# Writing out layer 1's loops over frames and chunks in a two-layer attention kernel

## The chip, the cores and the metric

The kernel runs on one core of one Trainium2 chip. The metric is the device time of one execution in microseconds; a run's figure is the median over its executions. A profiled execution gives, beside its own time, the span from its first to its last instruction.

## The reference

Two layers work on eight frames `x` of 128 channels and 96 x 96 positions. Layer 0 is an attention of each position over its neighbours in all frames and is not touched by the change. Layer 1, which is, treats each frame by itself:

```python
g_x = maxpool2(conv1x1(x, g_w, g_b)).reshape(b, CI, -1).transpose(0, 2, 1)
theta_x = conv1x1(x, theta_w, theta_b).reshape(b, CI, -1).transpose(0, 2, 1)
phi_x = maxpool2(conv1x1(x, phi_w, phi_b)).reshape(b, CI, -1)
attn = jax.nn.softmax(jnp.einsum('bqc,bck->bqk', theta_x, phi_x), axis=-1)
y = jnp.einsum('bqk,bkc->bqc', attn, g_x)
W_y = conv1x1(y as an image, W_w, W_b)
out = W_y * inv + (bn_beta - bn_mean * inv) + x     # inv = bn_gamma * rsqrt(bn_var + eps)
```

There are 9216 queries and, after the pooling, 2304 keys a frame, with 64 channels each.

## The kernel before

Each of the five engines has its own instruction stream, and they meet through semaphores only: an instruction increments one when it is done, and another waits until it has reached a value. The order on each engine is written by hand.

Layer 1 goes through a frame in 18 chunks (`CHUNKS`) of 512 queries, and through a chunk in 18 tiles (`KT`) of 128 keys. For each key tile TensorE makes scores with two matmuls (L1174, L1176) into `st_ps`; ScalarE takes the exponential into `probs` (L1339); GpSimd, or VectorE for every third tile, makes `probs_low`, what bfloat16 loses of `probs` (L1028); TensorE sums the values with eight matmuls a tile (L1191), four tiles later. Between these steps stand, at fixed tiles:

- for the next chunk, the row maxima: 20 matmuls `max_scores` (L1148) into the three buffers of `mx_ps`, each reduced on VectorE (`part_max`, L1439), put together, turned by TensorE (L1170) and laid into `q_mx` by ScalarE (L1320) and VectorE (L1449), which raises `maxrow_low`;
- for the chunk before, the end: VectorE divides (L1456 to L1465), TensorE turns `y_sb` (`turn_y`, L1199), ScalarE and VectorE make `y_hl` (L1325, L1471), TensorE multiplies by the output weights (`conv_out`, L1204 and L1205), ScalarE makes `z_sb` (L1330), GpSimd adds `x` (L1103) and SyncE stores;
- the query convolution two chunks ahead (`conv_q`, L1139);
- in chunks 3 to 14, the key and value convolution of the next frame, two matmul pairs a chunk (`conv_kv`, L1155, at tiles 14 and 16), pooled by VectorE (L1428). In every third of these chunks (u = 0) `conv_kv` also waits for `x_loaded`;
- in chunks 15 to 17, the next frame's keys and values are made ready (`next_keys`, `scale_v`, `turn_v`).

After the 18th chunk, `chunk.end` does what can't overlap: TensorE ends the values, ScalarE and VectorE make `k_hi` and `k_lo` (L1368, L1495) and the value tiles `v_t` (L1374, L1502, `v_ready`), and the last chunk is divided, turned and multiplied out.

The four computing engines run this through `chunk_loop` (L1031): a loop on the engine over the frames (L1035), in it three chunks written out, an inner loop over the four middle groups of three chunks (L1038), and three more chunks written out. The frame number is a register everywhere, so the value that a wait asks for and some addresses are computed in registers just before the waiting instruction:

```python
pe.wait_ge(mx_reduced, use + (1 - MX))     # use = b * FRAME_USES + ...
```

Such an instruction is of the engine's sequencer; the profile lists it as ALU_OP or FUSED_REGOPS, with a q behind the engine's name, and doesn't count it as busy. The helper `wait_apart` makes such values ahead of a wait that is known to have passed. SyncE has loops of its own for loads and stores, which the change leaves.

Of the kernel before, what the change touches and what calls it, by code (L numbers as in the profile page):

```python
# [29 lines left out]
QC = 512  # L30
UNROLL = 3
# [838 lines left out]
def layer1(nc, frames, x_dram, out_dram, g_w, g_b, theta_w, theta_b, phi_w, phi_b, W_w, W_b,  # L870
# [12 lines left out]
    CHUNKS = POS // QC  # L883
    GROUPS = CHUNKS // UNROLL
# [9 lines left out]
    KV_SLOTS = (14, 16)  # L894
# [15 lines left out]
    with ExitStack() as ctx:  # L910
        def sb(name, shape, dt=F32):
            return ctx.enter_context(nc.sbuf_tensor(name, shape, dt))

        def sem(name):
            return ctx.enter_context(nc.semaphore(name))

        x_sb = sb("x_sb", [P, 2, POS])
# [79 lines left out]
        stored = [sem(f"stored{u}") for u in range(UNROLL)]  # L997
# [9 lines left out]
        def parts_of(kt):  # L1007

            return range(min(kt, PART_SLOTS) * PARTS // PART_SLOTS, min(kt + 1, PART_SLOTS) * PARTS // PART_SLOTS)

        def uses_before(b, i, u):


            if isinstance(i, int):
                at = START_USES + i * PARTS + (NCONV if i >= UNROLL else 0)
                return b * FRAME_USES + at, at
            at = START_USES + UNROLL * (PARTS - USES) + u * USES
            return b * FRAME_USES + chunk_group[0] * (UNROLL * USES) + at, at

        chunk_group = [None]  # L1020

        def by_pool(kt):
            return kt % 3 < POOL_LOW
# [7 lines left out]
        def chunk_loop(eng, chunk):  # L1031


            chunk.start()
            with eng.Fori(0, frames) as b:  # L1035
                for u in range(UNROLL):
                    chunk(b, b * CHUNKS + u, u, u, u == 0, False)
                with eng.Fori(1, GROUPS - 1) as it:  # L1038
                    chunk_group[0] = it
                    for u in range(UNROLL):  # L1040
                        chunk(b, b * CHUNKS + it * UNROLL + u, it * UNROLL + u, u, False, False)
                for u in range(UNROLL):
                    i = CHUNKS - UNROLL + u
                    chunk(b, b * CHUNKS + i, i, u, False, i)
                chunk.end(b)

        block = ctx.enter_context(nc.Block())
# [45 lines left out]
        @block.gpsimd  # L1093
        def _(pool):
            pool.sem_inc(res_ready, CREDIT)
            for u in range(UNROLL):
                pool.sem_inc(stored[u], 16)

            def residual(b, g, i, u):
                pool.wait_ge(z_ready, g + 2)  # L1100
                pool.wait_ge(stored[u], (b * GROUPS + i // UNROLL + 1) * 16 if isinstance(i, int)
                             else (b * GROUPS + i[0] + 1) * 16)
                pool.tensor_tensor(res[:, u, :], z_sb[:, u, :],  # L1103
                                   x_sb[:, bass.ds(b % 2, 1), bass.ds(i * QC if isinstance(i, int)
                                                                      else i[0] * (UNROLL * QC) + i[1] * QC, QC)]
                                   .rearrange("p a n -> p (a n)"), ALU.add).then_inc(res_ready, 1)

            def chunk(b, g, i, u, first, last):
                before = (u + UNROLL - 1) % UNROLL
                for kt in range(KT):  # L1110
                    if by_pool(kt):
                        low_parts(pool, kt, g, low_pool)
                    if kt == 10 and not first:
                        residual(b, g - 1, chunk.before(i, u), before)

            def end(b):
                residual(b, (b + 1) * CHUNKS - 1, CHUNKS - 1, UNROLL - 1)

            def before(i, u):

                if isinstance(i, int):
                    return i - 1
                return (chunk_group[0] - 1, UNROLL - 1) if u == 0 else (chunk_group[0], u - 1)

            chunk.start, chunk.end, chunk.before = lambda: None, end, before
            chunk_loop(pool, chunk)

        @block.tensor
        def _(pe):
# [77 lines left out]
            def chunk(b, g, i, u, first, last):  # L1207
# [4 lines left out]
                for kt in range(KT):  # L1212
# [14 lines left out]
                    for part in parts_of(kt):  # L1227
                        max_scores((u + 1) % UNROLL, part, uses + used, at + used,
                                   k_next if i_st == CHUNKS - 1 else k_hi)
                        used += 1  # L1230
                    if not isinstance(i, int) and kt in KV_SLOTS:
                        if u == 0:
                            pe.wait_ge(x_loaded, (b + 2) * (16 * XLOADS))
                        n = u * len(KV_SLOTS) + KV_SLOTS.index(kt)
                        per_group = UNROLL * len(KV_SLOTS)
                        conv_kv((b + 1) % 2, (chunk_group[0] - 1) * (per_group * CONV) + n * CONV,
                                uses + used, at + used)
                        used += 1
# [57 lines left out]

            chunk.start, chunk.end = start, end
            chunk_loop(pe, chunk)

        @block.scalar  # L1300
# [102 lines left out]
        def _(dve):  # L1403
# [103 lines left out]
            def chunk(b, g, i, u, first, last):  # L1507
                i_st = None if isinstance(last, bool) else i
                uses, at = uses_before(b, i, u)
                used = 0  # L1510
                for kt in range(KT + 1):
                    if kt == LAG - 0 and not first:
                        divide(g - 1)
                    if kt > 0 and not by_pool(kt - 1):
                        low_parts(dve, kt - 1, g, low_dve)
                    if kt < KT:
                        for part in parts_of(kt):
                            reduce_max(part, uses + used, at + used)
                            used += 1
                    if kt == 8 and not first:  # L1520
                        low_y(g - 1)
                    if kt == 12:
                        low_q((u + 2) % UNROLL, g + 2)
                    if kt == 13:
                        finish_max(uses + PARTS)
                    if kt == 16:
                        low_max((u + 1) % UNROLL, g + 1)
                    if not isinstance(i, int) and kt in KV_SLOTS:
                        n = u * len(KV_SLOTS) + KV_SLOTS.index(kt)
                        per_group = UNROLL * len(KV_SLOTS)  # L1530
                        pool_kv((chunk_group[0] - 1) * (per_group * CONV // 4) + n * (CONV // 4), uses + used, at + used)
                        used += 1
                    if i_st == CHUNKS - 3 and kt == 14:
                        bias_v(uses + PARTS)
                    if i_st == CHUNKS - 3 and kt == 17:
                        bound_v(0, b + 2)
                    if i_st == CHUNKS - 2 and kt == 14:
                        bound_v(1, b + 2)
                    if i_st == CHUNKS - 2 and kt == 17:
                        factor_v(b + 2)  # L1540
# [95 lines left out]
```

## Time and profile before

| | |
|---|---|
| median of 3 runs | 5948.47 us (5945.62 to 5964.03) |
| profiled execution, its own time | 5972.37 us |
| its span | 5969.9 us |
| layer 1 in the span | from about 2520 us to the end |
| its frames | 433 us each |

Layer 0 and what stands ahead of it take the first 2.5 ms. Times in the rows are microseconds from the span's start unless marked ns. PE is TensorE's matmuls, PEld its weight loads, DVE VectorE, ACT ScalarE, POOL GpSimd, SP SyncE. A matmul's end is modelled in the profile; the starts are recorded.

### The profile page before, as it was taken

To read this page: it belongs to the slowest core of one execution; us is meant where nothing else is said; L and a number is where in the kernel's file an instruction comes from. 1 tells how busy PE (TensorE), PEld (TensorE's weight loads), DVE (VectorE), ACT (ScalarE), POOL (GpSimd) and SP (SyncE) were. 2 spreads that over 40 slices of the span, in tenths; PEclk is the share of its full clock that TensorE was granted. 3 is DMA by queue.
4 is the path that set the end of the run, shared out by engine and by line. 5 is a ranking of instruction groups with operands and counts; after the bars stand their busy time and mean duration, and the time that the engine had idled before them with its cause. 6 is when DMAs were issued, how large, how long until landed. Compare 5 with 4: busy or idle time off the path is not lost.

```text
span 5969.9 us, 216283 instructions
## 1 busy us (share of the span) xinstructions
PE 5486.2 (92%) x76678; PEld 3907.5 (65%) x77246; DVE 4750.5 (80%) x9870; ACT 3498.8 (59%) x6706; POOL 2930.9 (49%) x3129
## 2 busy tenths in 40 slices
PE   5989888989988989799999999999999999999999
PEld 3666666666666666466666666666666666666666
DVE  2667666666666666698899889899899889899888
ACT  1666566656666666355655655656656556556556
POOL 1334333334333334255555555555555556556555
PEclk8999999999999999799999999999999999999999
DMA  5544455444544444200100100100100100100000
GB/s 127 104 100 105 96 104 108 99 99 101 106 105 100 101 103 88 74 14 11 44 12 11 44 13 11 44 11 13 44 11 11 44 13 11 44 11 13 13 11 13
DMA packets 608096, 326.25 MB, mean 55 GB/s; under 512 B 571707, under 2 KB 573161, under 8 KB 602985
## 3 DMA queue, kind: packets, MB, share of 16 engines
q1 hardware_dynamic: 607273, 314.98, 22.4%
q8 instruction: 552, 9.04, 0.7%
q14 instruction: 271, 2.22, 0.1%
HBM read 206.63 MB, written 108.28 MB: 53 GB/s over the span
## 4 chain that ended last, share of the span: by engine, by line
PE 33%; DVE 17%; issue 8%; ACT 1%; DVEq 1%; DMA 0%; SPq 0%; ACTq 0%; POOL 0%; POOLq 0%
DVE part_max L1439 11%; PE o_ps L1191 9%; PE st_ps L1176 7%; PE mx_ps L1148 5%; PE st_ps L1174 4%; PE mx_ps L1155 2%; PE m_ps L1139 2%; DVE probs_low L1028 2%; DVE y_hl L1471 2%; PE m_ps L1204 1%; PE m_ps L1170 1%; DVE o_sb L1461 1%; DVE o_sb L1456 1%; PE m_ps L1205 1%; DVEq L1438 0%
## 5 line engine op out<-in xcount | busy, mean ns | idle before, releaser
L1028 POOL TENSOR_TENSOR probs_low<-probs 128x512 f16<-128x512 f32 x1728 | 1833.7, 1067 | 1469.1 <-ACT probs L1339 1447.9
L1339 ACT ACTIVATE probs<-st_ps 128x512 f32<-128x512 f32 x2592 | 1522.3, 594 | 890.7 <-PE st_ps L1176 881.0
L1439 DVE TENSOR_REDUCE part_max<-mx_ps 128x1 f32<-128x512 f32 (+1 forms) x2900 | 1674.8, 626 | 73.8 <-PE mx_ps L1148 68.9
L1176 PE MATMUL st_ps<-q_hl,k_hi 128*128 128x512 f32 x2592 | 1515.8, 585 | 22.5 <-issue 20.8
L1191 PE MATMUL o_ps<-v_t,probs 128*128 128x129 f16 x10368 | 1328.5, 223 | 8.6 <-DVE o_sb L1461 2.9
L1191 PEld LDWEIGHTS o_ps<-v_t,probs 128*128 128x128 bf16 x10368 | 930.5, 98 | 530.1 <-issue 370.0
L1191 PE MATMUL o_ps<-v_t,probs_low 128*128 128x65 f16 x10368 | 1027.7, 193 | 0.0
L845 POOL TENSOR_TENSOR probs_low<-probs 128x400 f16<-128x400 f32 x576 | 491.6, 854 | 1003.7 <-ACT probs L680 1003.7
L1148 PE MATMUL mx_ps<-k_hi,q_hl 128*128 128x512 f32 (+1 forms) x2720 | 888.8, 384 | 27.4 <-DVE part_max L1439 26.3
L1191 PEld LDWEIGHTS o_ps<-v_t,probs_low 128*128 128x128 f16 x10368 | 861.2, 99 | 43.1 <-issue 43.1
L1028 DVE TENSOR_TENSOR probs_low<-probs 128x512 f16<-128x512 f32 x864 | 801.3, 927 | 86.3 <-ACT probs L1339 81.8
L680 ACT ACTIVATE probs<-neg_s,lifted 128x400 f32<-128x400 f32 x576 | 360.8, 626 | 777.2 <-DVE lifted L764 777.1
L1174 PE MATMUL st_ps<-q_mx,k_lo 128*128 128x512 bf16 x2024 | 775.3, 383 | 6.2 <-DVE q_mx L1449 6.2
L1148 PEld LDWEIGHTS mx_ps<-k_hi,q_hl 128*128 128x128 f32 x2720 | 517.5, 190 | 213.8 <-DVE part_max L1439 111.0
L477 PE MATMUL y_ps<-g_far,p_t 80*32 80x192 bf16 x11520 | 504.4, 253 | 105.4 <-ACT p_t L685 51.7
L466 PE MATMUL s_ps<-th,q_all 128*32 128x240 f32 (+1 forms) x9216 | 532.4, 351 | 45.5 <-issue 43.0
L1176 PEld LDWEIGHTS st_ps<-q_hl,k_hi 128*128 128x128 f32 x2592 | 498.8, 192 | 50.9 <-issue 47.7
L477 PE MATMUL y_ps<-g_far,p_t_low 80*32 80x128 bf16 x11520 | 485.7, 223 | 18.9 <-issue 18.5
L761 DVE CUSTOM_DVE_ANT_0 neg_s<-s_ps,mask 128x400 f32<-128x400 f32 x576 | 329.3, 572 | 214.2 <-PE s_ps L466 198.9
L466 PEld LDWEIGHTS s_ps<-th,q_all 128*32 128x32 f32 x9216 | 246.9, 112 | 362.8 <-issue 268.2
L477 PEld LDWEIGHTS y_ps<-g_far,p_t 80*32 80x32 bf16 x11520 | 338.2, 99 | 175.3 <-issue 157.0
L685 ACT COPY p_t<-t_high_ps 80x640 bf16<-80x640 bf16 x576 | 387.6, 673 | 89.7 <-PE t_high_ps L555 88.9
(161 smaller groups left out, 8527.4 us busy)
## 6 DMA issues: line engine op xcount, KB each, us to landing
g_far<-layer_g SPq DMA_DIRECT2D x96, 720.0 KB, 5.8
x_lead<-in_x_dram SPq DMA_DIRECT2D x96, 384.0 KB, 5.9
x_row<-in_x_dram SPq DMA_DIRECT2D x96, 384.0 KB, 5.5
layer_out<-z_row SPq DMA_DIRECT2D x96, 384.0 KB, 6.5
x_sb<-layer_out SPq DMA_DIRECT2D x32, 1152.0 KB, 9.6
out_dram<-res SPq DMA_DIRECT2D x144, 256.0 KB, 2.0
layer_g<-g_parts SPq DMA_DIRECT2D x96, 288.0 KB, 3.3
gr_win<-rgb_fields_padded SPq DMA_DIRECT2D x480, 33.5 KB
```

Source lines behind the costliest of these rows:

```text
L466: mm = pe.matmul(s_ps[j * STRIP:(j + 1) * STRIP, ct % 2, at * KB:(at + n) * KB], q_all[:, u % R3, c0:c0 + STRIP_COLS, :].rearrange("p c f ...
L477: pe.matmul(y_ps[j * STRIP:(j + 1) * STRIP, 0:parts * CI], p[:, ct % 2, k, j * STRIP:(j + 1) * STRIP], g_far[:, slot, ct * NSTRIPS + j, 0: ...
L680: act.activation(probs[:, ct % RP, :], neg_s[:, ct % 2, :], ACT.Exp, bias=lifted[:, ct % 2:ct % 2 + 1], scale=-1.0, accum_out=sums[:, ct:c ...
L685: act.copy(p_t[:, par, :, :], th_ps[0:KB, 0:BLOCKS * P].rearrange("p (k q) -> p k q", q=P)).then_inc(t_act, 1)
L845: pool.tensor_tensor(probs_low[:, ct % RP, :], probs[:, ct % RP, :], high(probs[:, ct % RP, :]), ALU.subtract).then_inc(low_ready, 1)
L1028: eng.tensor_tensor(probs_low[:, kt % RING_P, :], probs[:, kt % RING_P, :], prob_high(kt), ALU.subtract).then_inc(done, 1)
L1148: pe.matmul(mx_ps[:, at % MX, 0:width], q_hl[:, u, (part // SUBS) * P:(part // SUBS + 1) * P], keys[:, key:key + width], start=True, stop= ...
L1174: pe.matmul(st_ps[:, kt % 2, :], k_lo[:, kt * P:(kt + 1) * P], q_mx[:, u, :], start=True, stop=False)
L1176: pe.matmul(st_ps[:, kt % 2, :], k_hi[:, kt * P:(kt + 1) * P], q_hl[:, u, :], start=False, stop=True).then_inc(st_done, 1)
L1191: mm = pe.matmul(out, part[:, q * P:(q + 1) * P], v, start=(kt == 0 and q % 2 == 0 and n == 0), stop=(kt == KT - 1 and n == 1), skip_group ...
L1339: act.activation(probs[:, kt % RING_P, :], st_ps[:, kt % 2, :], ACT.Exp).then_inc(exp_done, 1)
L1439: dve.tensor_reduce(part_max[:, part:part + 1], mx_ps[:, at % MX, 0:min(SUB, KEYS - part % SUBS * SUB)], AX.X, ALU.max).then_inc(mx_reduce ...
```

## The change

In layer 1 the two loops on the engines become loops of the program that writes the instructions. Every frame and chunk is written out, so frame and chunk numbers are plain integers, and all waits and addresses of the four computing engines are constants. A new helper tells the six outer chunks from the middle ones, which was told before by whether the chunk's number was an integer. The order of the work on each engine stays.

```diff
+        def at_edge(i):
+            return i < UNROLL or i >= CHUNKS - UNROLL
+
         def uses_before(b, i, u):
-            if isinstance(i, int):
+            if at_edge(i):
...
             chunk.start()
-            with eng.Fori(0, frames) as b:
-                for u in range(UNROLL):
-                    chunk(b, b * CHUNKS + u, u, u, u == 0, False)
-                with eng.Fori(1, GROUPS - 1) as it:
-                    chunk_group[0] = it
-                    for u in range(UNROLL):
-                        chunk(b, b * CHUNKS + it * UNROLL + u, it * UNROLL + u, u, False, False)
-                for u in range(UNROLL):
-                    i = CHUNKS - UNROLL + u
-                    chunk(b, b * CHUNKS + i, i, u, False, i)
+            for b in range(frames):
+                for i in range(CHUNKS):
+                    chunk_group[0] = i // UNROLL
+                    chunk(b, b * CHUNKS + i, i, i % UNROLL, i == 0, i if i >= CHUNKS - UNROLL else False)
                 chunk.end(b)
...
             def residual(b, g, i, u):
                 pool.wait_ge(z_ready, g + 2)
-                pool.wait_ge(stored[u], (b * GROUPS + i // UNROLL + 1) * 16 if isinstance(i, int)
-                             else (b * GROUPS + i[0] + 1) * 16)
+                pool.wait_ge(stored[u], (b * GROUPS + i // UNROLL + 1) * 16)
...
-                if isinstance(i, int):
-                    return i - 1
-                return (chunk_group[0] - 1, UNROLL - 1) if u == 0 else (chunk_group[0], u - 1)
+                return i - 1
...
-                    if not isinstance(i, int) and kt in KV_SLOTS:
+                    if not at_edge(i) and kt in KV_SLOTS:
```

## Rows read from the trace of the kernel before

**Rows 1.** Timeline of TensorE, L1205 alone: start, us, engine, line, operation.
```profile
2995.60 0.40 PE L1205 MATMUL m_ps<-y_hl,w_out_lo 128*128 128x512 f32 x1
3018.20 0.40 PE L1205 MATMUL m_ps<-y_hl,w_out_lo 128*128 128x512 f32 x1
3042.09 0.39 PE L1205 MATMUL m_ps<-y_hl,w_out_lo 128*128 128x512 f32 x1
3065.84 0.40 PE L1205 MATMUL m_ps<-y_hl,w_out_lo 128*128 128x512 f32 x1
3089.61 0.40 PE L1205 MATMUL m_ps<-y_hl,w_out_lo 128*128 128x512 f32 x1
```

**Rows 2.** Stretch of 16 chunks: busy us of each engine (instructions), clock, DMA.
```profile
2957.00:3340.00 383.00, 372.80 (x3446) 259.69 (x3508) 350.04 (x581) 227.60 (x381) 228.49 (x214) 1.00 0.03 12
```

**Rows 3.** Waits in layer 1: who <- for whom: us, times, longest.
```profile
PE m_ps L1204 <- DVE y_hl L1471: 51.8, 128, 1.6
...
PE mx_ps L1148 <- DVE part_max L1439: 26.3, 112, 0.2
...
PE st_ps L1176 <- issue: 20.8, 7, 3.2
...
PEld mx_ps L1155 <- issue: 8.8, 32, 0.3
```

**Rows 4.** Chain over a change of frame: start, us, what.
```profile
2929.03 2.90 issue
2931.93 0.61 PE m_ps L1199 x4
...
2934.08 0.79 PE m_ps L1204
...
2935.30 3.02 issue
2938.32 0.99 PE st_ps L1176
```

**Rows 5.** Timeline at that change, VectorE.
```profile
2927.98 2.60 DVE L1495 SCALAR_TENSOR_TENSOR k_lo<-kv_raw,cols,k_next 64x2304 bf16<-64x2304 f32 x1
```

**Rows 6.** Line L1035: ns min/median/max, first and last start.
```profile
L1035 DVEq COMPARE_BRANCH  x8: 50/56/56, 2933.4 to 5963.0; - x8
...
L1035 PEldq COMPARE_BRANCH  x8: 76/3697/3898, 2934.2 to 5963.8; - x8
...
L1035 ACTq COMPARE_BRANCH  x8: 40/45/45, 2935.4 to 5965.1; - x8
...
L1035 DVEq FUSED_REGOPS  x7: 62/63/67, 2936.4 to 5533.3; - x7
...
L1035 ACTq FUSED_REGOPS  x7: 59/59/59, 2937.9 to 5535.0; - x7
```

**Rows 7.** Line L1038, the same columns.
```profile
L1038 PEldq COMPARE_BRANCH  x32: 76/214/245, 2642.2 to 5885.6; - x32
```

**Rows 8.** Timeline at the change of frame, ScalarE; idle time before in brackets.
```profile
2935.34 0.78 ACT L1330 ACTIVATE z_sb<-m_ps,cols 128x512 f32<-128x512 f32 x1 [1.09 <-PE m_ps L1205]
2938.03 1.28 ACT L1339 ACT_TABLE_LOAD   x1 [1.92 <-issue]
2939.34 0.60 ACT L1339 ACTIVATE probs<-st_ps 128x512 f32<-128x512 f32 x1
```

**Rows 9.** Line L1145, columns as in rows 6.
```profile
L1145 PEldq ALU_OP  x2821: 32/32/32, 2526.7 to 5947.9; - x189
```

**Rows 10.** DMA queues from 3080 to 3290, then 2945 to 3070: packets, MB, share.
```profile
q1 hardware_dynamic: 1296, 2.36, 2.9%
...
q8 instruction: 11, 0.18, 0.6%
```

**Rows 11.** Chain from 4000 to 4080, one key and value convolution.
```profile
4008.42 0.65 PE mx_ps L1155 x2
```

**Rows 12.** Stretches after two changes of frame, columns as in rows 2.
```profile
2939.00:2944.00 5.00, 5.00 (x14) 2.80 (x14) 3.17 (x5) 2.42 (x5) 2.08 (x2) 0.52 0.89 294
...
3372.00:3377.00 5.00, 5.00 (x18) 2.79 (x17) 3.93 (x7) 3.55 (x7) 3.09 (x3) 0.81 0.91 319
```

More of the change, by code:

```diff
@@ L1100, in residual @@
                 pool.wait_ge(z_ready, g + 2)
-                pool.wait_ge(stored[u], (b * GROUPS + i // UNROLL + 1) * 16 if isinstance(i, int)
-                             else (b * GROUPS + i[0] + 1) * 16)
+                pool.wait_ge(stored[u], (b * GROUPS + i // UNROLL + 1) * 16)
                 pool.tensor_tensor(res[:, u, :], z_sb[:, u, :],
-                                   x_sb[:, bass.ds(b % 2, 1), bass.ds(i * QC if isinstance(i, int)
-                                                                      else i[0] * (UNROLL * QC) + i[1] * QC, QC)]
+                                   x_sb[:, bass.ds(b % 2, 1), bass.ds(i * QC, QC)]
                                    .rearrange("p a n -> p (a n)"), ALU.add).then_inc(res_ready, 1)
@@ L1527, in chunk @@
                         low_max((u + 1) % UNROLL, g + 1)
-                    if not isinstance(i, int) and kt in KV_SLOTS:
+                    if not at_edge(i) and kt in KV_SLOTS:
                         n = u * len(KV_SLOTS) + KV_SLOTS.index(kt)
```

## The prediction

> **What bounds the kernel now.** I first read the waits of the stretch in which layer 1 runs, then the chain over one change of frame, then the instructions on the loop lines, then single engines.
>
> Layer 1 takes 144 chunks. Within a frame they follow each other like clockwork: the second matmul of `conv_out` (L1205) comes once a chunk, and its starts lie 22.60 us apart in a chunk without key/value convolution and 23.89 or 23.75 us apart in chunks with it [rows 1]. There TensorE is the bound: its matmuls cover 372.80 us of a stretch of 383 us [rows 2]. What idle time it has is named by data: it waits for VectorE's `y_hl` (51.8 us over the layer) and for `part_max` (26.3 us) [rows 3]. No row says that a matmul in the middle of a frame waited for its own instruction stream, with one exception below.
>
> The change of frame is another stage with another limit. The chain there runs through two stretches that the profile calls issue: 2.90 us from 2929.03 and 3.02 us from 2935.30 [rows 4]. They look alike and are not. In the first, VectorE is at work on `k_lo` for 2.60 us from 2927.98 [rows 5] and only then divides the last chunk's values, which L1199 needs; that is data, and the change doesn't touch it. In the second, nothing is missing: TensorE's compare-and-branch of the frame loop (L1035) has a median of 3.7 us over eight frames; the shortest, 76 ns, must be the last, where the loop isn't taken again [rows 6]. The same branch on ScalarE shows 45 ns, but ScalarE's next instruction comes only at 2937.9, and VectorE's at 2936.4, though they had branched at 2935.4 and 2933.4 [rows 6]. All three engines jump back over the frame's whole code; I read the 2.5 to 3.7 us as the time until that code is there. The inner loop's branch (L1038) is taken three times a frame and has a median of 214 ns [rows 7]: its target is near. The interval from 3065.84, in which the sixth chunk gives over to the seventh and the branch falls, is 23.77 us long [rows 1], so it costs 0.02 us at most.
>
> **The change, part by part.** The durations are those of the profiled execution, 5972.37 us with a span of 5969.9; the median of the runs shown is 5948.47, 0.4% lower. I take the differences from the profiled one and put them to the median unchanged.
>
> 1. The branch of the frame loop goes on TensorE. The matmul after it waited for issue seven times, 20.8 us in all [rows 3]. When the jump is gone, what is late next? The scores of the new frame's first tile need `maxrow_low`, `khi_ready` and `klo_ready`: TensorE itself waited for the first before L1199, at 2931.93 [rows 4], and `k_lo` ended at 2930.58 [rows 5]. The first `max_scores` behind them need `v_ready`, which VectorE gives before `y_hl`, that is before 2934.08 [rows 4]. So nothing holds TensorE at 2935.30, and the 20.8 us come free. ScalarE must follow: it ends `z_sb` at 2936.12, sits 1.92 us, loads its function table in 1.28 us and starts the first exponential at 2939.34 [rows 8]. It is just in time for a TensorE that comes at 2938.32, so removing TensorE's jump alone would have bought nothing. But the change takes ScalarE's jump too, and I expect its table load to go with the loop whose head it stands at: the load stands before the first exponential of the frame [rows 8]. Then ScalarE is ready at 2936.12, when the first scores end (0.99 us after 2935.30 is 2936.3). VectorE and GpSimd are idle there. Term: -20.8 us.
>
> 2. In the chunk with u = 0 of each inner turn, TensorE's weight load of `conv_kv` (L1155) waits for issue, 8.8 us over 32 times [rows 3]. That is where the wait on `x_loaded` with a register's value stands before a second register wait. The load is partly hidden by the matmul before it; the chunk shows what is left, 23.89 against 23.75 us [rows 1], 0.14 us. Constants leave one plain semaphore instruction there. Term: 32 times 0.13 = -4.2 us, between 0 and -4.5.
>
> 3. The register arithmetic goes: L1145 alone has 2821 such instructions of 32 ns on TensorE [rows 9]. Everywhere else it is done while the engine has queued work. Cover: matmuls over 97% of the middle stretch [rows 2]. I cost it at nothing. The other end: TensorE's matmuls are idle 10.2 us in those 16 chunks [rows 2], 0.64 us each; if all of it were late issue, 126 such chunks would give -80 us. A loss from taking arithmetic away I exclude; where a wait loses the register instruction that carried it, a semaphore instruction of its own carries it, one for one. No wait is added, so nothing new queues behind one.
>
> 4. The code of the middle chunks now comes from memory once for each frame instead of staying in place. In 210 us of inner loop no instruction block was read at all, only 1296 packets of the stores; in 125 us of edge chunks 11 blocks of 16 KB came on q8 [rows 10]. The price is bounded by those edge chunks, which run from freshly read code: 22.60 us, against 23.75 less two key/value convolutions of 0.65 us each [rows 11], 22.45. So streaming costs between 0 and 0.15 us a chunk, for 96 middle chunks 0 to +14 us. The edge chunks' order differs slightly anyway, and no issue wait shows on their matmuls, so I take 0. SyncE's own loops, its register waits and every transfer stay as they are.
>
> 5. The granted clock. Around the jump it is 0.52 of full speed from 2939 to 2944 but 0.81 in the next change of frame's like stretch [rows 12]; the low level is 1.2 GHz. What falls is the same idle time before the jump, which stays. If the low clock ends as late as now, TensorE does the regained 3 us of work at half speed and keeps 1.5 us of it: +10 us over seven changes. If it ends earlier by as much as the work moves, nothing is lost; if by twice as much, the like is won. Since rows 12 show both a longer and a shorter low stretch, I take 0 and keep +10 and -10 us.
>
> Sum: -20.8 - 4.2 = -25.0 us, on the median 5923; I say 5922.
>
> The Trainium skill, Advanced Engine Details and Errata, section Control Flow Timing, gives about 108 ns for a compare-and-branch. By it the 39 branches would be worth 4 us, not 21; rows 6 and 7 have 3.7 us and 0.21 us for TensorE's two, and I go by them.
>
> **The rivals.**
>
> A. *The stall is only moved.* Without the jump, something else is late at the change of frame: ScalarE keeps its table load, or the next code block is not there because TensorE's reading of the stream stopped while it waited for `y_hl`. For it: ScalarE's first exponential starts now exactly when TensorE's scores end, so either one alone holds the path. Against: the edge chunks stream without such waits. If 1.9 to 3 us stay at each change, only term 2 and a little more are left: -4 to -12, 5936 to 5945.
>
> B. *Straight code is read too slowly.* Middle chunks, which ran in place, now wait for blocks. Bound by the rows it is +14 us at most, and the change then still gives -11. It decides from 0.26 us a chunk (25 / 96), and makes the kernel measurably slower from 0.45 us. The 11 blocks in 125 us [rows 10] are some 2.1 a chunk, 200 in the middle chunks; if one in fifteen showed whole, at the 3.7 us of rows 6, that would be +49 - 25: about 5972. Against it: the edge chunks show no more than 0.15. The Trainium skill, Runtime: NRT & Kernel Launch, section Instruction fetch mechanics, says that code beyond the instruction memory is streamed in 16 KiB blocks at a cost that is "mostly hidden"; by that sentence this rival would stay near 0, and the 11 blocks in the edge chunks agree with the block size.
>
> C. *More than that.* The instruction stream is a hidden limit in the middle too, and without register work TensorE and VectorE close up. Price: up to -80 us from term 3 on top; a quarter of it gives 5902. Against: the idle time is named by data, not issue.
>
> **How the numbers follow.** My forecast has 0.62, A 0.17, B 0.08, C 0.13. The forecast's own range is 5912 to 5940: the clock's bound below, three quarters of the clock's and the streaming's bounds together above. A measurement of this kernel can tell about 0.3%, 17.8 us, from no change. Of the forecast I put 0.07 at a gain below that; with A this makes the same 0.24, slower 0.08, faster 0.55 + 0.13 = 0.68. The range that holds 8 in 10 runs from 5890, leaving out the far half of C, to 5946, leaving out B and a little of A.
>
> **What would show it.** In the profile after: no compare-and-branch of L1035 or L1038; the gap between L1205 and the next scores at a change of frame near zero, seven times; no table load at L1339 at a change of frame; all middle chunks at 23.75 us. The step on streaming is wrong if matmuls wait for issue in the middle chunks; the step on register work is wrong if those chunks fall below 23.7 us. The prediction is wrong on the whole if a gap of 2 us or more stays at the change of frame, whatever it is named, or if the low clock lasts beyond it.

## The result, and the profile after

The changed kernel takes 5927.32 us (median of 8 runs, 5915.28 to 5944.89) against 5963.18 us (8 runs, 5945.62 to 5968.39) for the kernel before in the same comparison: ratio 0.9947, 95% interval 0.993 to 0.9965. That is 0.5% faster. The profiled execution takes 5923.63 us, with a span of 5921.8.

The total is a blunt measure here. Layer 0, which the change leaves alone, ends at times that differ from one execution to the next. The rows of one instruction show it best: the second matmul of `conv_out` comes 144 times, once a chunk, and the last columns of its line are its first and last start. First the kernel before, then the one after, where L1205 has become L1198:

```profile
L1205 PE MATMUL m_ps<-y_hl,w_out_lo x144: 388/397/632, 2540.0 to 5964.3; 128*128 128x512 f32 x144
```

```profile
L1198 PE MATMUL m_ps<-y_hl,w_out_lo x144: 387/397/629, 2524.9 to 5916.3; 128*128 128x512 f32 x144
```

From the first to the last are 3424.3 us before and 3391.4 after. So 32.9 us were won in layer 1, and the other 15.1 us by which these two executions differ were there when layer 1 began. Everything below goes by this layer time and by its 143 intervals, which repeat within 0.06 us in one place of the frame, its end and the change of frame excepted.

| the interval ends in | before, us | after, us | times | in all |
|---|---|---|---|---|
| chunks 2, 3 | 22.60 | 22.45 | 16 | -2.4 |
| chunks 4, 7, 10, 13 (the wait on `x_loaded`) | 23.89 | 23.67 | 32 | -7.0 |
| chunks 5, 6, 8, 9, 11, 12, 14 | 23.75 | 23.67 | 56 | -4.5 |
| chunks 15, 16 | 22.93, 24.26 | 22.88, 24.19 | 8 each | -1.0 |
| chunk 17, the last | 21.75 | 22.54 | 8 | +6.3 |
| the end of the frame | 18.85 | 18.83 | 8 | -0.2 |
| chunk 1 of the next frame (change of frame) | 38.01 | 34.55 | 7 | -24.2 |

The means are worked out from the starts of those matmuls over the eight frames. The timeline of after in the frame that [rows 1] show:

```profile
2975.78 0.39 PE L1198 MATMUL m_ps<-y_hl,w_out_lo 128*128 128x512 f32 x1
2998.25 0.40 PE L1198 MATMUL m_ps<-y_hl,w_out_lo 128*128 128x512 f32 x1
3021.94 0.39 PE L1198 MATMUL m_ps<-y_hl,w_out_lo 128*128 128x512 f32 x1
3045.59 0.39 PE L1198 MATMUL m_ps<-y_hl,w_out_lo 128*128 128x512 f32 x1
3069.23 0.40 PE L1198 MATMUL m_ps<-y_hl,w_out_lo 128*128 128x512 f32 x1
```

The spacing is 22.47, 23.69, 23.65, 23.64 where it was 22.60, 23.89, 23.75, 23.77: a little is gone from every chunk, not only from the one with `x_loaded`.

The chain over the change of frame, to be read beside [rows 4]:

```profile
2912.89 2.90 issue
2915.80 0.97 PE m_ps L1192 x4
...
2918.30 0.80 PE m_ps L1197
2919.10 0.43 PE m_ps L1198
2919.53 0.88 PE st_ps L1169
```

The first stretch of 2.90 us, in which VectorE makes `k_lo`, is still there. The second is gone: the scores follow `conv_out` at once. TensorE's waits in layer 1, as in [rows 3], no longer have a line for it, while what VectorE owes has grown a little:

```profile
PE m_ps L1197 <- DVE y_hl L1464: 51.9, 127, 1.6
PE mx_ps L1141 <- DVE part_max L1432: 30.2, 119, 0.6
PE m_ps L1192 <- issue: 23.2, 8, 2.9
```

The last of these lines is the first stretch, at the eight ends of a frame. ScalarE at the same place, as in [rows 8]:

```profile
2919.56 0.78 ACT L1323 ACTIVATE z_sb<-m_ps,cols 128x512 f32<-128x512 f32 x1 [1.09 <-PE m_ps L1198]
2920.44 0.60 ACT L1332 ACTIVATE probs<-st_ps 128x512 f32<-128x512 f32 x1
```

There is no jump and no table load: the exponential follows `z_sb` directly. The two tables of the DMA queues, first over 210 us of middle chunks, then over the whole execution, show what the straight code costs in transfers; [rows 10] have no instruction block in the first:

```profile
q8 instruction: 15, 0.25, 0.5%
...
q8 instruction: 648, 10.62, 0.8%
```

Over the whole execution it was 552 blocks and 9.04 MB before.

### The profile page after: what moved, and what is told of

It reads as the page before. It is cut to its first block, busy times and chain, and to the rows that moved or that the text cites. A ratio compares the mean times of both kernels' runs of the same rounds, so it can differ in the third digit from the quotient of the medians.

```text
span 5921.8 us, 197960 instructions
## 1 busy us (share of the span) xinstructions
PE 5454.8 (92%) x76678; PEld 3893.5 (66%) x77246; DVE 4755.7 (80%) x9870; ACT 3489.1 (59%) x6699; POOL 2927.5 (49%) x3129
## 3 DMA queue, kind: packets, MB, share of 16 engines
q1 hardware_dynamic: 607273, 314.98, 22.6%
## 4 chain that ended last, share of the span: by engine, by line
PE 31%; DVE 25%; issue 1%; ACT 1%; DMA 0%; SPq 0%; POOL 0%; POOLq 0%; ACTq 0%
DVE part_max L1432 15%; PE o_ps L1184 8%; PE st_ps L1169 7%; PE mx_ps L1141 4%; PE st_ps L1167 4%; DVE probs_low L1031 4%; PE mx_ps L1148 2%; PE m_ps L1132 2%; DVE y_sb L1458 2%; DVE y_hl L1464 2%; PE m_ps L1197 1%; PE m_ps L1163 1%; DVE o_sb L1454 1%; DVE o_sb L1449 1%; PE m_ps L1198 1%
```

## The experiments

Layer time and intervals of each run, in us. "kv, first" are the chunks with `x_loaded`, "kv, other" the middle ones without.

| run | kv, first | kv, other | last chunk | change of frame | layer 1 |
|---|---|---|---|---|---|
| before | 23.89 | 23.75 | 21.75 | 38.01 | 3424.3 |
| after | 23.67 | 23.67 | 22.54 | 34.55 | 3391.4 |
| frames written out, inner loop kept | 23.76 | 23.76 | 22.53 | 34.65 | 3402.0 |
| inner loop written out, frames kept | 23.77 | 23.78 | 21.76 | 37.98 | 3421.7 |
| TensorE alone | 23.77 | 23.77 | 22.61 | 36.96 | 3420.2 |
| all but ScalarE | 23.77 | 23.77 | 22.61 | 37.19 | 3422.9 |
| ScalarE alone | 23.84 | 23.70 | 22.38 | 37.85 | 3423.1 |
| TensorE and ScalarE | 23.67 | 23.67 | 22.52 | 34.57 | 3392.6 |
| before, two waits of ScalarE swapped | 23.84 | 23.69 | 22.49 | 37.79 | 3423.3 |
| after, VectorE takes tiles 0, 3, 6 ... | 25.69 | 25.63 | 25.58 | 37.05 | 3678.1 |
| after, VectorE takes tiles 1, 4, 7 ... | 23.72 | 23.72 | 23.51 | 34.49 | 3416.0 |
| after, division in another order | 23.80 | 23.79 | 23.00 | 34.42 | 3418.0 |
| after, `scale_v` at tiles 1 and 6 | 23.67 | 23.68 | 22.55 | 34.59 | 3390.5 |
| after, `y_sb` ahead of GpSimd | 23.63 | 23.63 | 22.51 | 34.39 | 3384.0 |

The columns are means over the frames; where "last chunk" is 22.38 and 22.49, single frames have either some 21.75 or some 22.6, of which more below. Eight of these have one execution each, and their totals say little: the first `conv_out` lies anywhere from 2503.1 to 2550.0 us in these runs.

**Which loop.** One switch for each engine says whether its loop over frames and its inner loop are written out; the kernel before has both off everywhere.

```diff
+        WRITTEN_OUT = {'PE': (True, False), 'ACT': (True, False), 'DVE': (True, False), 'POOL': (True, False)}
...
+            if frames_out:
+                for b in range(frames):
+                    frame(b)
+            else:
+                with eng.Fori(0, frames) as b:
+                    frame(b)
```

Frames only (True, False):

> Only the loop over frames is written out; the inner loop over the middle groups stays on all four engines, with its registers. Starts of the second conv_out matmul are 38.0 us apart over a change of frame before the change and 34.5 after it, middle chunks 23.75 us (23.89 with u = 0) before and 23.67 after. If the code that must be fetched after the long jump is the cause of the large part, the change of frame falls to 34.5 here, seven times 3.5 us, and the middle chunks stay at 23.75 and 23.89. If register work is the cause everywhere, the outer chunks and the change of frame gain as after the change but only because their values are constants, and a kernel that keeps the jump with fewer registers would gain as well; this run alone doesn't tell that apart, the next one does.

Inner loop only (False, True):

> Only the inner loop is written out; the loop over frames stays, and with it the frame number in a register in every chunk. If the long jump is the cause, the change of frame stays at 38.0 us or gets longer. Middle chunks now come from straight code but still compute registers: if reading the code in costs something, they go above 23.75 us, up to 23.90; if it is free, they stay at 23.75, and the 23.67 after the change is then from the constants. With u = 0 they stay at 23.89, since both waits still take register values.

The change of frame is won by the first (34.65) and untouched by the second (37.98). The second also gives a price for straight code in the middle chunks: 23.78 against 23.75, 0.03 us a chunk or 3 us over 96. It is a net price, since the arithmetic on the frame number is still in it and that on the group number is not.

What the `x_loaded` chunks had above the others (0.14 us) vanished in both, against both expectations. The registers tell why. In the first run the frame number is a constant, and with it the value that the wait on `x_loaded` asks for; one register wait of the two is left. In the second the frame number is a register, but the wait's register instruction, which stands 32 times in the kernel before, is left only once a frame, in chunk 3. Before, and with the inner loop written out:

```profile
L1233 PEldq FUSED_REGOPS  x32: 37/37/37, 2590.7 to 5834.1; - x32
```

```profile
L1252 PEldq FUSED_REGOPS  x8: 37/37/37, 2581.6 to 5608.8; - x8
```

In these eight chunks both waits that the prediction named still take registers. The weight load of `conv_kv` waits 0.13 us for issue there, where it was 0.28, and the interval is 23.77 all the same. Behind them the register instruction for the addresses of `conv_kv` itself takes 96 ns there; before, it took 177, and a further ALU_OP followed. So the two waits alone don't lengthen a chunk; with that longer arithmetic behind them they did. The 0.08 us that the other middle chunks lose after the change vanished in neither run.

**Which engine.** TensorE alone written out, then all but ScalarE, ScalarE alone, and TensorE with ScalarE:

```diff
+        WRITTEN_OUT = {'PE': (True, True), 'ACT': (False, False), 'DVE': (False, False), 'POOL': (False, False)}
```

> Only TensorE's loops are written out, ScalarE, VectorE and GpSimd keep theirs. If ScalarE's jump and table load stand right behind TensorE's, the change of frame stays within 0.5 us of 38.0; if TensorE's fetch alone held it, it falls to 34.5. Middle chunks: if the gain there comes from TensorE's constants, 23.67 us in all, with no difference for u = 0; if from VectorE's, 23.75 with u = 1 and 2.

> All loops are written out but ScalarE's. If either jump alone holds the path, the change of frame stays within 0.5 us of 38.0 though TensorE has no jump; if ScalarE's was hidden behind TensorE's with room to spare, it falls by 1 us or more. Middle chunks about 23.67.

> Only ScalarE's loops are written out; TensorE, VectorE and GpSimd keep theirs. If the 0.1 us that every middle chunk won comes from ScalarE's waits, the chunks with u = 1 and 2 fall from 23.75 us to 23.67 here, and u = 0 to about 23.80, since TensorE's own 0.13 us stays. If it comes from the interplay of all engines' constants, they stay at 23.75. The change of frame: with TensorE's jump alone left, within 1 us below 38.0, as with ScalarE's alone left (37.2).

> The kernel before with the loops written out on TensorE and ScalarE alone; VectorE and GpSimd keep theirs, with VectorE's jump back of 3.0 us. Theory (the change of frame is held by TensorE's jump and by ScalarE's jump with its table load, both at once, and either alone keeps most of it: 37.0 and 37.9 us were seen with one of them left): the change of frame is at 34.5 to 34.9 us as with all four written out. Rival (VectorE's jump is next in line, since its first part_max of the new frame comes only after it): 35.3 to 36.5. Middle chunks at 23.67 to 23.70; the interval that ends in the last chunk at 22.4 to 22.6.

TensorE alone bought 1.05 us of 3.46, all but ScalarE 0.82, ScalarE alone 0.16. The first two lie between the outcomes that were expected, and in both the middle chunks stayed at 23.77, where 23.67 was expected or allowed for. TensorE and ScalarE together bought all of it (34.57 against 34.55), so VectorE's and GpSimd's loops cost nothing that shows. Timed against the kernel before, the pair is at 0.9964 (0.9942 to 0.9986). The traces name the other half each time. With TensorE alone written out, ScalarE still jumps and loads its table, and TensorE waits for its exponential; the timeline of ScalarE, then TensorE's wait, of that run:

```profile
2921.05 0.78 ACT L1349 ACTIVATE z_sb<-m_ps,cols 128x512 f32<-128x512 f32 x1 [1.09 <-PE m_ps L1224]
2923.94 1.28 ACT L1358 ACT_TABLE_LOAD   x1 [2.12 <-issue]
2925.24 1.08 ACT L1358 ACTIVATE probs<-st_ps 128x512 f32<-128x512 f32 x2
...
PE st_ps L1193 <- ACT probs L1358: 12.5, 7, 2.2
```

With ScalarE alone written out, the wait of seven times is TensorE's own again:

```profile
PE st_ps L1193 <- issue: 20.3, 7, 3.1
```

What TensorE alone still won has its reason in the first fence: it had two tiles of scores ready, so ScalarE did two exponentials in one go (x2) where before it waited for the second.

**Where the rest of the middle chunks came from.** Of the runs with some loops left, the middle chunks without `x_loaded` fell only where ScalarE's were gone (23.70 and 23.67, against 23.76 to 23.78). In ScalarE's code two waits stand ahead of each exponential, `st_done` and `pv_done`; one sits on the exponential itself, and with a register's value the other is carried by a register instruction. In the kernel before, over the first five tiles of a chunk, `st_done`, which comes last, is on that register instruction, and the exponential starts 115 ns behind the modelled end of its scores (median). In the later tiles, and in all tiles after the change, it starts 37 ns behind, some 80 ns less. The line of that instruction, from 2545 us on:

```profile
L1338 ACTq ALU_OP  x675: 35/35/35, 2550.0 to 5937.9; - x169
```

The next run is the kernel before with nothing but the order of the two waits changed:

```diff
-                    act.wait_ge(st_done, g * KT + (kt + 1))
                     if not (first and kt < RING_P):
                         act.wait_ge(pv_done, g * KT + (kt + 1 - RING_P))
+                    act.wait_ge(st_done, g * KT + (kt + 1))
```

> The kernel before, all loops kept; on ScalarE the wait for the buffer (pv_done) stands ahead of the wait for the scores (st_done). So in the first tiles of a chunk the wait that ends last sits on the exponential itself, no longer on the register instruction ahead of it. If that place is what costs 0.08 us a tile and 0.1 us a chunk, u = 1 and 2 fall from 23.75 to 23.67 with all registers kept, and the chunk before the last rises from 21.75 towards 22.54, since VectorE's y_sb then meets GpSimd again. If the number of register instructions on ScalarE matters rather than their place, the chunks stay near 23.75, or fall by a part only, since this order needs fewer of them as well.

All loops are still there, and these chunks fall from 23.75 to 23.69; the exponentials of the first tiles now start 38 ns behind their scores. It is the place that counts and not the number: from the first `conv_out` to the last ScalarE has 3516 register instructions in both kernels, while the run with the frames written out has 2376 of them, the 115 ns and 23.76 us. (The swapped kernel has fewer semaphore instructions of their own on ScalarE, 151 against 1998; after the change there are some 2600, so their number isn't it either.) The last 0.02 us came only with TensorE's loops written out as well, 23.67 in the pair, and no run says by which instruction. The way from ScalarE to TensorE shows in one wait, that of the weight loads of the values for GpSimd's `probs_low`, which follows the exponential. Before, after, and with the waits swapped:

```profile
PEld o_ps L1191 <- POOL probs_low L1028: 102.0, 301, 0.7
```

```profile
PEld o_ps L1184 <- POOL probs_low L1031: 48.3, 205, 0.3
```

```profile
PEld o_ps L1191 <- POOL probs_low L1028: 21.9, 60, 0.7
```

This wait shows the way and not the price: it is shortest in the swapped kernel, which gained less than the change.

**The loss in the last chunk.** The interval that ends there became 0.79 us longer. VectorE's division `y_sb` takes 0.43 us there before and 1.25 us after, and GpSimd's operation of the fifth tile begins 0.08 us behind it before and 0.07 us ahead of it after. Two kernels change GpSimd's timing. They give VectorE other tiles of `probs_low` than every third from the third on (TensorE's counts of them follow):

```diff
-            return kt % 3 < POOL_LOW
+            return kt % 3 != 0
```

> The kernel after, with VectorE taking the low parts of tiles 0, 3, 6, ... in place of 2, 5, 8, ... . If y_sb (VectorE, two operands in SBUF) is slow because a GpSimd instruction runs at that moment, its mean of about 1 us changes with the pattern, and the chunk before the last leaves 22.54 us. If it is slow for its own sake, it stays. Middle chunks may go either way by some tenths; no theory here says which.

and, with `kt % 3 != 1`,

> The same with VectorE taking tiles 1, 4, 7, ... . The same question: y_sb's duration moves with the pattern if it is contention with GpSimd, and stays if it is its own.

The mean of `y_sb` moved with the pattern (0.88 us after, 1.14 and 0.52 us), so its length is a matter of GpSimd's timing. The time didn't follow it. With the second pattern `y_sb` takes 0.43 us in the middle chunks, but VectorE's `probs_low` behind it takes 1.03 there, and the chunks were no shorter; in the last chunk `y_sb` was still long, 1.30 us. The first pattern lost 1.96 us a chunk, TensorE waiting 242.7 us for `part_max`. Three kernels then went at the meeting itself. The first changes the division, in short:

```diff
-                dve.tensor_copy(o_sb, o[LO:VW])
-                dve.reciprocal(o_rec, o[CI])
-                dve.tensor_tensor(o_sb, o_sb, o[0:CI], ALU.add)
-                dve.tensor_tensor(y_sb, o_sb, o_rec, ALU.mult)
+                dve.reciprocal(o_rec, o[CI])
+                dve.tensor_tensor(o_sb, o[LO:VW], o_rec, ALU.mult)
+                for q in range(QT):
+                    dve.scalar_tensor_tensor(y_sb[q], o[q, 0:CI], o_rec[q], o_sb[q], ALU.mult, ALU.add)
```

> The changed kernel with the division of a chunk done in another order of operations: the reciprocal first, then one product of the low part, then four instructions that multiply the high part out of PSUM and add the low part. VectorE's y_sb, which has two operands and its result in SBUF and takes 0.43 us or 1.25 us, is gone. Theory (y_sb is long when GpSimd's probs_low runs beside it, and TensorE waits for it in the last chunk of a frame): the interval between two conv_out that ends in the last chunk, 22.54 us after the change and 21.75 before, comes to 21.9 or below, eight times, -5 to -6 us; other middle chunks stay at 23.67 or fall by up to 0.1; the total of layer 1 is 3378 to 3386 against 3391. Rival (that interval is longer for another reason in the last chunk, and y_sb only shows it): it stays within 0.2 of 22.54. A miss by the other side: the four small instructions cost more than 0.25 us each, and every chunk is longer.

It was no gain (ratio to the kernel before 0.9994, 0.9974 to 1.0015), by the miss that the expectation names last: the interval came to 23.00, and the middle chunks to 23.79. Its four instructions, with one operand in PSUM, took 0.28 us each although GpSimd's operation was under way, but together they are longer than the one in its short form, and they keep the values' PSUM tile busy to the end: TensorE waits 90.1 us for that, 135 times, where after it waited 2.4 us. The second moves ScalarE's two scalings:

```diff
-                    if i_st == CHUNKS - 1 and kt in (2, 5):
-                        scale_v(kt // 5, b + 2)
+                    if i_st == CHUNKS - 1 and kt in (1, 6):
+                        scale_v(kt // 6, b + 2)
```

> The changed kernel with ScalarE's two scale_v of the last chunk at tiles 1 and 6 in place of 2 and 5. Theory (the loss in the last chunk is a matter of which of two instructions starts first, 0.06 us apart): the order flips back, y_sb is short there, and the interval that ends in the last chunk comes from 22.54 to 21.75 to 22.0 us. Rival (a resource is short in that chunk, and its order of instructions doesn't matter): it stays within 0.2 of 22.54. All other intervals as after the change, 23.67 in the middle and 34.55 at the change of frame.

The third makes GpSimd wait for the division, in all chunks but a frame's first:

```diff
                     if by_pool(kt):
+                        if kt == LAG and not first:
+                            pool.wait_ge(y_ready, g)
                         low_parts(pool, kt, g, low_pool)
```

> The changed kernel, where GpSimd waits in each chunk but a frame's first, ahead of its probs_low of the fifth tile, until VectorE's y_sb of that chunk is done. Theory (a VectorE instruction with both operands in SBUF ends 0.28 us after the GpSimd instruction that was under way when it began, and this is what lengthens the last chunk): y_sb takes 0.43 us everywhere, in place of 0.88 on the mean, and the interval that ends in the last chunk comes from 22.54 to 21.7 to 21.9 us, eight times, -5 to -6 us. In the other chunks VectorE has 0.5 us more ahead of y_hl, for which TensorE waits 51.9 us in the layer after the change: if that time passes on, they fall from 23.67 towards 23.3 and the layer by up to 50 us more; if another pair of instructions meets instead, they stay at 23.6 to 23.7. Rival (the time of y_sb isn't what holds the last chunk, as moving scale_v suggests, where y_sb fell to 0.80 us and the interval stayed at 22.55): it stays within 0.2 of 22.54 with y_sb at 0.43.

In the second `y_sb` of the last chunk came to 0.80 us, in the third to 0.42 us in every chunk, and the interval stayed at 22.55 and 22.51. Read by the numbers, the rival held both times, and the theory as I had put it fell. The timelines of VectorE and GpSimd in the last chunk of the last frame say why. Before:

```profile
5938.96 0.43 DVE L1465 TENSOR_TENSOR y_sb<-o_sb,o_rec 128x256 f32<-128x256 f32 x1
...
5941.10 0.69 DVE L1028 TENSOR_TENSOR probs_low<-probs 128x512 f16<-128x512 f32 x1
...
5944.02 0.74 DVE L1471 SCALAR_TENSOR_TENSOR y_hl<-m_ps,v_unscale,y_hl 64x512 fp32r<-64x512 f32 x1
...
5938.04 2.25 POOL L1028 TENSOR_TENSOR probs_low<-probs 128x512 f16<-128x512 f32 x2 [1.86 <-ACT probs L1339]
```

After:

```profile
5890.78 1.26 DVE L1458 TENSOR_TENSOR y_sb<-o_sb,o_rec 128x256 f32<-128x256 f32 x1
...
5893.75 0.68 DVE L1031 TENSOR_TENSOR probs_low<-probs 128x512 f16<-128x512 f32 x1
...
5896.63 0.74 DVE L1464 SCALAR_TENSOR_TENSOR y_hl<-m_ps,v_unscale,y_hl 64x512 fp32r<-64x512 f32 x1
...
5889.72 2.04 POOL L1031 TENSOR_TENSOR probs_low<-probs 128x512 f16<-128x512 f32 x2 [1.79 <-ACT probs L1332]
```

With `scale_v` moved:

```profile
5894.18 0.80 DVE L1458 TENSOR_TENSOR y_sb<-o_sb,o_rec 128x256 f32<-128x256 f32 x1
...
5896.70 1.14 DVE L1031 TENSOR_TENSOR probs_low<-probs 128x512 f16<-128x512 f32 x1
...
5900.00 0.74 DVE L1464 SCALAR_TENSOR_TENSOR y_hl<-m_ps,v_unscale,y_hl 64x512 fp32r<-64x512 f32 x1
...
5896.25 1.04 POOL L1031 TENSOR_TENSOR probs_low<-probs 128x512 f16<-128x512 f32 x1 [1.55 <-ACT probs L1332]
```

With GpSimd held back:

```profile
5887.21 0.42 DVE L1460 TENSOR_TENSOR y_sb<-o_sb,o_rec 128x256 f32<-128x256 f32 x1
...
5889.35 1.51 DVE L1031 TENSOR_TENSOR probs_low<-probs 128x512 f16<-128x512 f32 x1
...
5893.02 0.74 DVE L1466 SCALAR_TENSOR_TENSOR y_hl<-m_ps,v_unscale,y_hl 64x512 fp32r<-64x512 f32 x1
...
5889.27 2.48 POOL L1031 TENSOR_TENSOR probs_low<-probs 128x512 f16<-128x512 f32 x2 [0.52 <-ACT probs L1334]
```

`y_sb` and VectorE's `probs_low` both have two operands in SBUF. Where a GpSimd operation began first, `y_sb` ends 0.28 us behind that one's end (after: 5889.72 + 2.04 = 5891.76, and `y_sb` ends at 5892.04), and `probs_low` 0.55 us behind (held back: the first of the two, 1.04 us, ends at 5890.31, and `probs_low` at 5890.86). From the start of `y_sb` to that of `y_hl`, which TensorE needs, are 5.06 us before, 5.85 after, 5.82 and 5.81. Before, neither of the two was held up. In all the others one of them was, or both, and the sum is some 0.8 us each time: moving `scale_v` split it between the two, and holding GpSimd back let `probs_low` come earlier, to 0.08 us behind a GpSimd operation. So the meeting is the cause, and neither experiment removed it; each changed its victim.

The best evidence is within two runs whose last chunk has both lengths. With ScalarE alone written out, the interval is 21.73 to 21.75 us in two frames and 22.59 to 22.61 in six, in one execution of one kernel; in the kernel before with the waits swapped it is 21.75 in one frame and 22.58 to 22.62 in seven. In the three short ones, by the trace's starts, GpSimd's operation begins 0.01 or 0.02 us behind `y_sb`, which takes 0.43; in the thirteen long ones it begins up to 0.05 us ahead or at the same instant, and `y_sb` takes 1.27 to 1.32. The first two frames of ScalarE alone, 22.59 and then 21.75 us:

```profile
2876.02 1.31 DVE L1484 TENSOR_TENSOR y_sb<-o_sb,o_rec 128x256 f32<-128x256 f32 x1
...
2881.92 0.74 DVE L1490 SCALAR_TENSOR_TENSOR y_hl<-m_ps,v_unscale,y_hl 64x512 fp32r<-64x512 f32 x1
...
3309.20 0.43 DVE L1484 TENSOR_TENSOR y_sb<-o_sb,o_rec 128x256 f32<-128x256 f32 x1
...
3314.25 0.74 DVE L1490 SCALAR_TENSOR_TENSOR y_hl<-m_ps,v_unscale,y_hl 64x512 fp32r<-64x512 f32 x1
```

The middle chunks have the meeting too, before and after: from the start of `y_sb` to that of `y_hl` they take 5.89 us before and 5.81 after, with `y_sb` at 1.01 and 0.93 us and `probs_low` at 1.00. So the last chunk of the kernel before was not the rule; it had the lucky order.

The Trainium skill, SBUF — State Buffer, section Who interferes with whom, has this as a rule: a VectorE instruction with two SBUF inputs contends with a GpSimd instruction that reads SBUF, and the order of issue decides who blocks. The rows agree, the 0.28 us of the instructions with an operand in PSUM among them.

The last kernel is nevertheless the fastest of this study: 5918.53 us (6 runs), ratio to the kernel before 0.992 (0.9898 to 0.9942), layer 3384.0, 7.4 us less than the changed kernel. The 95% intervals of the two ratios overlap, so the lead over the changed kernel rests on its trace: 0.04 us in each ordinary chunk, 0.26 at the end of a frame and 0.16 at its change.

## Why the prediction was right

The forecast was -25.0 us in layer 1; the layer gave -32.9, and the ratio says -0.53% (-0.35 to -0.7), 21 to 42 us. The main mechanism was right, a term was taken at nothing that wasn't, and a loss was missed. Part of the hit is luck. The gain that wasn't forecast and the loss that wasn't partly cancel. And the forecast of 5922 us was set from a median of 5948.47 us, where the kernel before took 5963.18 in the comparison; so 5927.32 lies near it although more was won than forecast.

1. *TensorE's jump, -20.8.* Right in place and size: the 20.8 us of issue are gone from the waits. That ScalarE must follow, and that its table load would go with the loop, was right, and the pair of runs with one of the two left shows that both were needed. "Removing TensorE's jump alone would have bought nothing" was a little too hard: it bought 1.05 us at each change, since more scores were ready for ScalarE.
2. *The wait on `x_loaded`, -4.2.* Right in size: the 0.14 us above the other middle chunks are gone, 4.5 us. The cause was drawn too narrow: in the eight chunks that kept both register waits, 23.77 us show no loss, so the address arithmetic behind them belongs to it.
3. *Register arithmetic, 0.* This is the term that was mis-sized, by the mark set in the prediction: the middle chunks are at 23.67 us, below 23.7. The 88 middle chunks gave 0.08 us each beside term 2, chunks 2 and 3 0.15, chunks 15 and 16 0.06: 10.4 us in all. The bound was right and the reason for zero was not. I had looked for late issue on TensorE alone; the arithmetic itself was covered, but on ScalarE a register instruction held the wait that ends last, and its 80 ns reached TensorE, in part at least through GpSimd. Swapping two waits in the kernel before gave 0.06 of the 0.08.
4. *Straight code, 0.* Right: 0.03 us a chunk, net. Rival B is refuted; after the change no matmul of a middle chunk waits for issue. The 0.15 us that the prediction left open for streaming in the edge chunks was arithmetic: chunks 2 and 3 run from freshly read code as before and are now at 22.45.
5. *The granted clock, 0.* It helped a little. The change of frame won 3.46 us where the jump is worth 2.97 (20.8 / 7), 3.4 us in all. In the 20 us behind the last `conv_out` of a frame the mean clock over the seven changes is 0.80 before and 0.90 after; the windows at the first change, before and then after (the third number from the right is the clock):

```profile
2934.67:2954.67 20.00, 16.98 (x112) 11.06 (x112) 12.99 (x22) 9.75 (x15) 9.50 (x9) 0.77 0.67 253
```

```profile
2918.90:2938.90 20.00, 19.90 (x155) 13.13 (x156) 16.12 (x27) 11.59 (x20) 11.85 (x12) 0.90 0.63 250
```

   The low level is half speed, so 0.10 over 20 us is some 4 us less at it. The idle wait was 3 of them, and the fourth gave back half of itself, 0.5 us. That is an estimate from the mean clocks; it fits the intervals, and no run changed the clock alone. These 3.4 us lie well inside the +10 and -10 us that were kept.
6. *The last chunk, not foreseen: +6.3.* The prediction excluded a loss from taking arithmetic away, and nothing in it asked what an engine that comes 0.15 us earlier would meet. It is no price of the gain under 3 alone: with TensorE's loops written out and ScalarE's kept the interval is 22.61, though the middle chunks without `x_loaded` gained nothing, and with ScalarE's alone written out it is long in six of eight frames. Shifts on either engine let GpSimd begin ahead of `y_sb` or level with it.

Terms 1 and 2 as measured are -20.8 and -4.5, term 3 -10.4, the clock -3.4, the last chunk +6.3: -32.8, against -32.9. They divide up one table, so that they add up is no test of them. Rival A didn't come, and of rival C a small part did, 10 of its 80 us. Most of the idle time on which rival C was priced, 0.64 us a chunk, probably comes from the meeting and not from register work. In the last chunk of the second frame TensorE's matmuls are busy 21.72 of 21.75 us before, without the meeting, and 21.93 of 22.54 after, with it (columns as in [rows 2]):

```profile
3327.16:3348.91 21.75, 21.72 (x210) 15.30 (x212) 21.39 (x39) 15.79 (x25) 14.50 (x14) 1.00 0.04 14
```

```profile
3305.65:3328.19 22.54, 21.93 (x210) 15.32 (x212) 22.18 (x39) 15.80 (x25) 13.76 (x14) 1.00 0.04 13
```

With the meeting there were 0.61 us of idle time where there had been 0.03, and the middle chunks have the meeting as well. That it makes their idle time is not shown, since no run took it out of them.

## What to carry to other kernels

A loop's branch back over long code cost TensorE, VectorE and ScalarE 2.5 to 3.7 us each here; look for it where all engines meet, and take it from all those that hold the path within a microsecond or so of each other, since one alone paid 0.16 or 1.05 of the 3.46 us. Where a wait needs a register's value, put the wait that ends last directly ahead of the instruction that needs it, on every engine in the chain and not only on the bound one. Before shifting an engine by a tenth of a microsecond, list the VectorE instructions with two SBUF operands and the GpSimd operations near them: two frames of one run here differ by 0.84 us through which of them begins first.

## What was not expected of the hardware

- A jump back over a frame's code stopped TensorE for 3.0 us and brought a table load of 1.28 us on ScalarE each time, while running straight through such code cost 0.03 us a chunk, net. The Trainium skill, Runtime: NRT & Kernel Launch, section Instruction fetch mechanics, says that a taken branch whose target isn't in the window forces a fetch before execution goes on; the 3.7 us of [rows 6] agree with it in kind, and it names no price.
- A margin of 0.01 to 0.02 us in the starts decided 0.8 us, between frames of one run. Between runs it is the same: with the inner loop written out, GpSimd's operation began 0.05 us behind `y_sb`, and the interval was 21.76 us; with TensorE alone written out it began at the same instant, `y_sb` took 1.32 us, and the interval was 22.61.
- The interval that ends in chunk 15 is 22.88 us after, 0.79 below the middle chunks; there too neither `y_sb` (0.42 us) nor VectorE's next `probs_low` (0.68 us) is held up. With VectorE on tiles 1, 4, 7 that `probs_low` takes 1.05 us there, and the interval is 23.74. Whether an order without the meeting in every chunk would give 0.8 us a chunk was not tried.
